# Decoder layer on one core: the turning of k moved from TensorE to VectorE and a copy within SBUF, and the chunk products regrouped

**Profiler page.** The page is one execution under the profiler, slowest core; times in us unless marked ns, Lnnn a source line. Parts: engine busy times, 40 slices in busy tenths (PEclk is TensorE's granted clock), DMA queues, the critical chain, the costliest instruction groups (busy, mean ns, idle before and its releaser), DMA issues.

```text
span 616.6 us, 11857 instructions
## 1 busy us (share of the span) xinstructions
PE 599.8 (97%) x4353; PEld 361.6 (59%) x4353; DVE 435.5 (71%) x779; ACT 223.2 (36%) x442; POOL 339.2 (55%) x345
## 2 busy tenths in 40 slices
PE   5999999999999999999999999999999999999996
PEld 4776687677876787667555444454444544444443
DVE  4858867787777866888976976878567686564434
ACT  6443430343124331448736611257202563023310
POOL 4169685869659675766655574442424433246333
PEclk9999999999999999999999999999999999999999
DMA  7703212241213312622352846328453150510001
GB/s 206 204 19 105 86 53 103 65 139 34 79 57 102 102 34 103 165 94 53 104 86 44 154 80 147 142 42 156 75 103 135 33 120 15 105 55 31 0 1 69
DMA packets 128753, 53.94 MB, mean 87 GB/s; under 512 B 97360, under 2 KB 112720, under 8 KB 128720
## 3 DMA queue, kind: packets, MB, share of 16 engines
q1 hardware_dynamic: 127520, 52.99, 33.5%
q10 hardware_dynamic: 1200, 0.53, 0.3%
HBM read 38.82 MB, written 14.68 MB: 87 GB/s over the span
## 4 chain that ended last, share of the span: by engine, by line
PE 86%; DVE 6%; ACT 4%; POOL 1%; issue 1%; DMA 1%; DVEq 0%; POOLq 0%; ACTq 0%
PE bank L945 23%; PE bank L1527 14%; PE bank L959 13%; PE bank L858 8%; PE bank L1538 7%; PE bank L1625 6%; PE bank L1487 3%; PE bank L1563 3%; PE bank L1492 2%; PE bank L1508 2%; PE bank L1547 1%; PE bank L1573 1%; PE bank L1590 1%; PE bank L1583 1%; DVE fu L1149 1%
## 5 line engine op out<-in xcount | busy, mean ns | idle before, releaser
L945 PE MATMUL bank<-x2t_hi,wgu 128*128 128x512 f16 x384 | 145.7, 379 | 0.9 <-DVE fu L1149 0.9
L945 PE MATMUL bank<-x2t_lo,wgu 128*128 128x512 f16 x384 | 145.5, 379 | 0.0
L716 POOL TENSOR_TENSOR fu_lo<-fu,fu_hi 128x512 f16<-128x512 f32 x48 | 57.2, 1192 | 102.4 <-ACT fu_hi L821 102.3
L959 PE MATMUL bank<-wdn,fu_hi 128*128 128x512 bf16 (+2 forms) x204 | 73.6, 367 | 0.7 <-POOL wdn L720 0.7
L959 PE MATMUL bank<-wdn,fu_lo 128*128 128x512 bf16 (+2 forms) x204 | 73.5, 366 | 0.0
L1365 POOL TENSOR_TENSOR rs<-ss_e,neg_half 128x16 f32<-128x16 f32 x16 | 48.5, 3033 | 40.5 <-DVE ss_e L1763 40.5
L945 PEld LDWEIGHTS bank<-x2t_hi,wgu 128*128 128x128 f16 x384 | 37.5, 98 | 48.9 <-DVE fu L1149 2.7
L827 ACT ACTIVATE th<-bank,tanh_scale 128x512 f32<-128x512 f32 x48 | 32.8, 683 | 86.2 <-PE bank L945 86.2
L945 PEld LDWEIGHTS bank<-x2t_lo,wgu 128*128 128x128 f16 x384 | 37.6, 98 | 43.6
L1342 POOL TENSOR_TENSOR raw<-raw,magic 128x512 f32<-128x512 f32 x36 | 50.6, 1406 | 15.2 <-DVE magic L1706 15.2
L1144 DVE SCALAR_TENSOR_TENSOR tu<-th,bank 128x512 f32<-128x512 f32 x48 | 32.7, 682 | 19.6 <-ACT th L827 19.5
(11 more groups left out here) (223 smaller groups left out, 1388.8 us busy)
## 6 DMA issues: line engine op xcount, KB each, us to landing
xy<-in_x_dram SPq DMA_DIRECT2D x32, 256.0 KB, 4.3
x_scratch<-xy SPq DMA_DIRECT2D x16, 256.0 KB, 3.2
x1n<-x_scratch SPq DMA_DIRECT2D x16, 256.0 KB, 4.0
out_dram<-y SPq DMA_DIRECT2D x15, 256.0 KB, 2.0
raw<-in_L_ffn_gate_w_dram SPq DMA_DIRECT2D x12, 256.0 KB, 2.7
raw<-in_L_ffn_up_w_dram SPq DMA_DIRECT2D x12, 256.0 KB, 2.9
raw<-in_L_ffn_down_w_dram SPq DMA_DIRECT2D x12, 256.0 KB, 2.6
x1b<-x_scratch SPq DMA_DIRECT2D x48, 64.0 KB, 2.3
```

The source lines that it names most:

```text
L716: nc.gpsimd.tensor_tensor(fu_lo[:, f, :], fu[:, f % 2, :], fu_hi[:, f, :], ALU.subtract).then_inc(flo_done, 1)
L945: mm = nc.tensor.matmul(bank[first_bank + f % 2][:], wgu[:, w, k, f * P:(f + 1) * P], xt[:, k, :], start=(k + q == 0), stop=(k == K - 1 an ...
L959: mm = nc.tensor.matmul(bank[4 + t % 2 + h][:, cols], fa[:, f, t * P:(t + 1) * P], wdn[:, f, cols], start=(f + q == 0), stop=(f == FT - 1 ...
```

**Old kernel.**

| what | value |
|---|---|
| time, median of 3 runs | 618.53 us (618.19 to 620.19) |
| the profiled execution | 618.54 us, span 616.6 us |
| granted TensorE clock, mean | 0.998 |
| PE (TensorE matmul) busy | 599.8 us, 97% of the span |
| PEld (TensorE weight load) busy | 361.6 us, 59% |
| DVE (VectorE) busy | 435.5 us, 71% |
| ACT (ScalarE) busy | 223.2 us, 36% |
| POOL (GpSimd) busy | 339.2 us, 55% |
| share of PE in the chain that ended last | 86% |

**Computes.**

```python
def step(S, inp):
    qb, kb, vb = inp
    scores = jnp.einsum('bchd,bshd->bhcs', qb, kb) * D[None]
    o_intra = jnp.einsum('bhcs,bshd->bchd', scores, vb)
    o_inter = jnp.einsum('bchd,bhde->bche', qb, S) * q_decay[None, :, :, None]
    S_new = chunk_decay[None, :, None, None] * S + jnp.einsum('bshd,bshe->bhde', kb * k_decay[None, :, :, None], vb)
    return (S_new, o_intra + o_inter)
...
q = jax.nn.silu(jnp.einsum('bnd,de->bne', x, Wq).reshape(b, n, H, hd))
k = jax.nn.silu(jnp.einsum('bnd,de->bne', x, Wk).reshape(b, n, H, hd))
v = jax.nn.silu(jnp.einsum('bnd,de->bne', x, Wv).reshape(b, n, H, hd))
o, _ = lightning_attn(q, k, v, log_decay)
```

**Patch.** The identity products on TensorE are dropped. VectorE turns k in blocks of 32 by 32, taking every fourth row of the sequence into one block, so that in the result `kt` one partition holds four neighbouring rows of the sequence. Four copies within SBUF, one for each head and issued by SyncE, spread them over 128 partitions (`kn`). ScalarE scales `kn` in place, in a stage of its own ("k_scale"). On SyncE the loads of the raw weight pieces now stand behind these copies. In PSUM bank 5 one use for each group falls away.

The order changes too. The state product comes behind the next group's k and behind the weight preparation of its group; all four chunks of "values" are followed by the gate product and then by the twelve products with the state together ("inter", chunks 1 to 3, four heads each).

```diff
-B5_USES = 1 + 3 * G
+B5_USES = 1 + 2 * G
...
-            kn = s1("kn", [P, C - 1, P])
+
+            kn = s1("kn", [P, J, C - 1, HD])
...
+            kt = s1("kt", [P, HD // 8, C - 1, HD])
...
-                    st += [("q_decay",) + later, ("state", b, g)]
+                    st += [("q_decay",) + later, ("k_scale", b, g)]
                     if g == 0:
                         st.append(("prep", b, 0))
                     if g in (1, 3):
                         st.append(("prep", b, (2, 5)[g // 2]))
-                    st.append(("k",) + later)
+                    st += [("k",) + later, ("state", b, g)]
+                    x_step = g == G - 2 and nb is not None
                     if g >= 1:
                         st.append(("turned_back", b, g - 1))
+                    raw_pieces = [("raw", b, r + 2) for r in ((), (1, 2), (3,), (4, 5))[g]]
+                    if not x_step:
+                        st += [("k_turn",) + later] + raw_pieces
                     for c in range(C):
                         if g == G - 2 and nb is not None:
                             st.append(("x", nb, c))
                         st.append(("values", b, g, c))
                         if c == 1:
-                            st.append(("gate", b, g))
+                            if x_step:
+                                st += [("k_turn",) + later] + raw_pieces
                         if c == 1 and g >= 1:
                             st.append(("ot", b, g - 1))
-                    st += [("gated", b, g), ("k_turned",) + later, ("norm_factors", b, g), ("prep", b, (1, 3, 4, 6)[g])]
+                    st += [("gate", b, g), ("inter", b, g), ("gated", b, g), ("norm_factors", b, g), ("prep", b, (1, 3, 4, 6)[g])]
...
+                    elif name == "k_turn":
+
+                        g = a[0]
+                        sp.wait_ge(kt_done, b * G + g + 1)
+                        for j in range(J):
+                            sp.dma_start(kn[:, j, :, :].rearrange("p c e -> p (c e)"),
+                                         kt[j * HD:(j + 1) * HD, :, :, :].rearrange("a r c e -> a (r c e)")
+                                         ).then_inc(kn_moved, 16)
...
-                    elif name == "k_turned":
-                        act.wait_ge(b5_ps, b5_result(b, b5_use("kn", a[0])))
-                        if isinstance(b, int) and b == 0 and a[0] == 0:
+                    elif name == "k_scale":
+                        g = a[0]
+                        act.wait_ge(kn_moved, 16 + 16 * J * (b * G + g + 1))
+                        if isinstance(b, int) and b == 0 and g == 0:
                             act.wait_ge(tables_done, 1)
-                        turned = bank[5][:, 0:(C - 1) * P].rearrange("p (c s) -> p c s", c=C - 1)
                         for j in range(J):
-                            h = a[0] * J + j
-                            r = slice(j * HD, (j + 1) * HD)
-                            mm = nc.scalar.activation(kn[:, :, r], turned[:, :, r], ACT.Identity,
+                            h = g * J + j
+                            mm = nc.scalar.activation(kn[:, j, :, :], kn[:, j, :, :], ACT.Identity,
                                                       scale=kdec_t[:, h:h + 1])
-                        mm.then_inc(b5_done, 1)
+                        mm.then_inc(kn_done, 1)
...
-                    if c == 1:
+
+                    if c == C - 1:
                         pe.wait_ge(qd_ready, b * G + g + 1)
                         pe.wait_ge(b5_done, b5_read(b, b5_use("state", g)))
...
-                    if c >= 1:
+                    if c == 0:
+                        mm.then_inc(pv_done, 1)
+
+                def inter(b, g):
+                    for c in range(1, C):
+                        span = slice(c * P, (c + 1) * P)
                         for j in range(J):
                             r = slice(j * HD, (j + 1) * HD)
                             mm = nc.tensor.matmul(bank[4][r, span], state[r, c - 1, :], qd[r, g % 2, c - 1, :],
                                                   start=False, stop=True, skip_group_check=True)
-                    mm.then_inc(pv_done, 1)
+                        mm.then_inc(pv_done, 1)
...
-                    elif name == "k_turned":
-                        g = a[0]
-                        pe.wait_ge(qkv_done, qkv_read(b, pa_use("k", g)))
-                        pe.wait_ge(b5_done, b5_free(b, b5_use("kn", g)))
-                        for c in range(C - 1):
-                            mm = nc.tensor.transpose(bank[5][:, c * P:(c + 1) * P], kf[:, c * P:(c + 1) * P], ident[:])
-                        mm.then_inc(b5_ps, 1)
...
                         pe.wait_ge(b5_done, b5_free(b, b5_use("state", g)))
+                        pe.wait_ge(kn_done, b * G + g + 1)
...
+                    elif name == "k_turn":
+                        g = a[0]
+                        dve.wait_ge(qkv_done, qkv_read(b, pa_use("k", g)))
+                        dve.wait_ge(kn_moved, 16 + 16 * J * (b * G + g))
+                        nc.vector.transpose(kt[:].rearrange("p r c e -> p c r e"),
+                                            kf[:, 0:(C - 1) * P].rearrange("p (c a r) -> p c r a", c=C - 1, r=HD // 8)
+                                            ).then_inc(kt_done, 1)
```

More of the change, by code:

```diff
@@ L207, in build @@
             state_step, ogt_ready, sq_ready = sem("state_step"), sem("ogt_ready"), sem("sq_ready")
+            kt_done, kn_moved, kn_done = sem("kt_done"), sem("kn_moved"), sem("kn_done")
             ss_summed, ss_done, rs_ready = sem("ss_summed"), sem("ss_done"), sem("rs_ready")
@@ L236, in build @@
             SC_BANK = (2, 3, 6, 7)
-            B5_ORDER = [("kn", 0), ("g1", 0), ("state", 0), ("gate", 0)]
-            for g in range(1, G):
-                B5_ORDER += [("kn", g), ("state", g), ("gate", g)]
+            B5_ORDER = [("g1", 0)]
+            for g in range(G):
+                B5_ORDER += [("state", g), ("gate", g)]
             def b5_use(name, g):
@@ L303, in first_batch_start @@
                         ("q", 0, 0), ("k", 0, 0), ("setup", 0, 4), ("v", 0, 0), ("v", 0, 1), ("setup", 0, 5),
-                        ("k_turned", 0, 0), ("q_decay", 0, 0), ("v", 0, 2), ("v", 0, 3), ("g1", 0), ("wo", 0),
+                        ("k_turn", 0, 0), ("raw", 0, 2), ("q_decay", 0, 0), ("v", 0, 2), ("v", 0, 3), ("g1", 0), ("wo", 0),
                         ("tables", 0)]
@@ L313, in last_batch @@
                 weights = st.index(("k", b, g - 1)) + 1
-                loads = st.index(("k", b, g)) + 1
+                loads = st.index(("k_turn", b, g)) + 1
                 ctx = st.index(("values", b, g - 1, 1))
@@ L317, in last_batch @@
                     ("X", "loads")] + st[loads:ctx] + [("X", "ctx")] + st[ctx:] + [
-                    ("scores", b, g), ("probs", b, g), ("norm_factors", b, g - 1), ("X", "qk_hi"), ("state", b, g), ("X", "qk_lo"),
-                    ("prep", b, 4), ("values", b, g, 0), ("values", b, g, 1), ("gate", b, g), ("X", "en", 0, 1),
+                    ("scores", b, g), ("probs", b, g), ("k_scale", b, g), ("X", "qk_hi"), ("state", b, g), ("norm_factors", b, g - 1), ("X", "qk_lo"),
+                    ("prep", b, 4), ("values", b, g, 0), ("values", b, g, 1), ("values", b, g, 2), ("values", b, g, 3), ("gate", b, g),
+                    ("X", "en", 0, 1),
                     ("turned_back", b, g - 1), ("ot_hi", b, g - 1), ("X", "soft", 0, 1), ("ot_lo", b, g - 1),
-                    ("X", "x1t", 0, 1), ("values", b, g, 2), ("values", b, g, 3), ("gated", b, g), ("X", "squares", 0),
+                    ("X", "x1t", 0, 1), ("inter", b, g), ("gated", b, g), ("X", "squares", 0),
                     ("X", "x1t_lo", 0, 1), ("X", "en", 2, 3), ("norm_factors", b, g), ("prep", b, 5), ("out_part", b, 0),
@@ L1265, in stage @@
                         load_raw(b, 1)
-                        load_raw(b, 2)
+                    elif name == "raw":
+                        load_raw(b, a[0])
                     elif name == "prep":
-                        if 1 <= a[0] < PREP - 2:
+                        if a[0] == PREP - 3 or isinstance(b, int) and a[0] in (4, 5):
                             load_raw(b, a[0] + 2)
@@ L1437, in stage @@
                             act.wait_ge(sc_ps, m)
+                            act.wait_ge(kt_done, m)
                         nc.scalar.activation(dst, bank[n % 2][:], ACT.Silu).then_inc(qkv_done, 1)
@@ L1567, in stage @@
                         values(b, *a)
-                    elif name == "k_turned":
-                        g = a[0]
-                        pe.wait_ge(qkv_done, qkv_read(b, pa_use("k", g)))
-                        pe.wait_ge(b5_done, b5_free(b, b5_use("kn", g)))
-                        for c in range(C - 1):
-                            mm = nc.tensor.transpose(bank[5][:, c * P:(c + 1) * P], kf[:, c * P:(c + 1) * P], ident[:])
-                        mm.then_inc(b5_ps, 1)
```

(5 more changed lines are left out.)

**Outcome.** Change in run time: +0.97%.

The changed kernel takes 624.68 us, median of 6 runs (624.08 to 626.37); the kernel before, in the same sessions, 618.69 us (618.19 to 620.19, 6 runs). The ratio is 1.0097, 95% interval 1.0085 to 1.0108: slower by 6 us. The forecast was 612.5 us, range 606.5 to 617.5. The two profiled executions took 618.54 and 625.35 us, so their traces differ by 7 us and not by 6.

The account below looks back on a forecast made before the run. TensorE, busy 97% of the span, was taken to bound the attention as long as VectorE keeps up. Gross gain about 12 us less 6 us of stalls for the states gives 6 us net: 612.5 us, range 606.5 to 617.5.

Parts of the forecast that it names:

- what TensorE no longer does (12 us): TensorE's stream: dropped identity products, 5 to 8 us, plus regrouping, 5 to 6 us; gross gain about 12 us.
- waits for the states (5 to 6 us): TensorE at "inter": state sums, now behind weight preparation, come late in groups 1 and 3; 5 to 6 us over the batches.
- the copies have a whole group of time to land: Copies of k after its turning: a whole group to land, so no cost was put into the sum.
- the turning of k was to cost VectorE little: VectorE: turning k, 0.6 to 1 us, mostly fills the 0.70 us it waited for ScalarE before ot_lo.
- The gross gain: TensorE, all groups: identity products removed and small products regrouped, together about 12 us before what is given back.
- the regrouping with the new order: TensorE: six blocks of small products merged into two save 0.3 to 0.4 us a group, 5 to 6 us in all.
- the identity products: TensorE: sixteen blocks removed, 0.3 to 0.5 us each, 5 to 8 us in all.
- The stall of 1.3 us in group 3: TensorE reaches "inter" at about 142.3 us, states ready only near 143.6 us: some 1.3 us of stall.
- that of 0.4 us in group 1: TensorE ahead of "inter" in group 1: a stall for the states of perhaps 0.4 us.
- none in group 0: TensorE ahead of "inter": no stall for the states in groups 0 and 2.
- The way that the prediction named to the other side: Strided turning far over 1 us, VectorE behind, output product waits for ot_lo every batch: about 621 us; slower had chance 0.09.

**Why the prediction was wrong.**

The forecast was 6 us faster, 612.5 us; measured is 6 us slower, 624.68 us. It weighed what TensorE no longer does (12 us) against waits for the states (5 to 6 us), and took the rest as free. A middle batch is one of the two between the first and the last of the four sequences.

**The main cause of the loss: the copies of k within SBUF are issued by SyncE, whose program order puts them in line with its other loads.** The prediction's step "the copies have a whole group of time to land" is the one that failed first: it gave the copies no place in SyncE's queue, and the weight pieces none behind them. It holds in the middle batches, where no wait for a moved k is seen. In group 1 of the last batch k was turned at 243.42 us, its copies were issued only from 251.54 us on, behind a weight piece and the first loads of the cross-attention, and TensorE stood for 5.58 us. The queue also works the other way round: the weight pieces now stand behind the copies, each set of which takes about 2.5 us or more to issue, and VectorE, which prepares the pieces ahead of the next scores, waits for them for 5.6 us in all, where the kernel before shows no such wait.

That this is the cause is shown by putting it right step by step. With the copies of that group ahead of the first loads the kernel took 623.24 us; with the state sums there also ahead of VectorE's work on the cross-attention weights 622.02 us; with the first weight piece also ahead of the copies in every group 619.41 us; with the other loads of the last batch also behind the copies 618.13 us. That is 6.5 us less than the changed kernel, and the whole loss; 5.3 us of it came with the three steps on SyncE (1.4, 2.6 and 1.3 us) and 1.2 us with the one on the order of VectorE and TensorE. The executions of the first two of these kernels overlap (621.68 to 623.59 and 621.47 to 622.69 us), so how those 2.6 us divide between them is not shown. All of the change's arithmetic was still in the last kernel: only the places of loads, and in the last batch of state sums, scales and cross-attention weights, were altered. The same moves were not tried without the copies. The Trainium skill, DMA: Bandwidth & Descriptors, section "Anatomy of one DMA", gives a fixed cost of about 2.0 us for a DMA on GpSimd's path. The copies here, of 48 KB each, go by SyncE, which is another path, and land in a median of 2.0 us, about the same; no run here tries them on GpSimd's. The time that counted was ahead of that, in the queue.

**The queue explains why the kernel got slower, but only half of why the forecast was missed.** With all four steps the kernel is still 5.6 us above the forecast of 612.5. A second step failed as well: the turning of k was to cost VectorE little, so that it keeps up with the shorter stream on TensorE, and it did not keep up. With all of the new order but k still turned on TensorE, a middle batch took 67.5 us, 1.0 us of it waits; the changed kernel takes 67.6 us, 3.4 us of it waits. So the 2.3 us that the dropped identity products freed in a batch came back whole as waits for VectorE. With the first weight piece ahead of the copies a middle batch took 67.0 us with 2.8 us of waits left, for the states and the turned x, and no run that moved loads took these away.

**No single wait was worth its length.** Taking the 5.58 us away alone gained 1.4 us, since the state sums were held at the same place by VectorE's wait for the scales, and TensorE stood 4.54 us for them. Filling the wait with 24 unused products kept the clock at full speed there and brought the next scores 2.15 us forward, and the kernel took 625.38 us all the same: TensorE then waited 3.24 us for a VectorE that waited 2.90 us for a weight piece, and the clock fell after that wait instead, to 0.72.

**The gross gain was judged rightly, or a little low.** The forecast was 12 us over 16 groups, 0.75 us for each. A middle batch takes 67.6 us from scores to scores where it took 68.1, and holds 3.4 us of new waits, so 3.9 us left its stream, 0.97 us for a group. Worked out from the batch times less their waits, the regrouping with the new order is 1.6 us of that, 0.4 us for a group as forecast (0.3 to 0.4), and the identity products are 2.3 us, 0.56 us for a group, where the forecast had 0.3 to 0.5. The Trainium skill, TensorEngine Tiling (Array Packing), section "Key Properties", says that a change of tiling mode drains TensorE. The trace fits that, though it shows only the time and no drain: four small products alone take 0.35 us and the twelve with the state together 0.79 us, against 1.05 us for three lone blocks. The regrouping needs the other part, though: the regrouping alone, with k still turned on TensorE, took 619.65 us and gained nothing, because the identity products then waited some 0.8 us in two groups of each batch for the PSUM bank that the later gate held.

**The waits for the states were foreseen, but too small, and others were not foreseen.** The stall of 1.3 us in group 3 was measured at 1.11 us, that of 0.4 us in group 1 at 0.78 us, none in group 0 at 0.23 us. The wait stands ahead of the fourth chunk of the scores' products with v, not ahead of the products with the state as the prediction had it, so neither that chunk nor the gate product covers it. Not foreseen were 0.75 us for the scores times their decay and 0.49 us for the turned x in group 2. Together that is 3.4 us for a middle batch, where the prediction had 1.7, and 1.7 for each of four batches is 6.8 us and not the 5 to 6 us that it put into its sum. The net gain there is 0.5 us for a batch and not 3.0 - 1.7 = 1.3.

**The later state product has a price of its own.** The kernel before with the regrouping and the later state product, but without any copy, took 621.58 us, 1.9 us more than with the regrouping alone, mostly in one wait of 2.52 us in the last batch, where the state sums fall behind VectorE's work on the cross-attention weights. The prediction looked at a middle batch and took the last one to be like it. The copies, with the identity products gone in exchange, then add the other 3.1 us up to 624.68. Moving the weight preparation behind the state sums, which looks like the remedy, made it far worse, 635.5 us: the waits for the states fell to 0.23 us, but VectorE came to turning k 3 us later in group 1 (12.1 us after the scores instead of 9.1), the copies waited for that and a weight piece stood behind the copies, and TensorE waited up to 2.9 us for the scores times their decay.

**The turning of k on VectorE took as long as expected, but only part of it was free.** It took 0.86 us, strides included, against an estimate of 0.6 to 1 us. VectorE's waits for ScalarE ahead of splitting the output, which the prediction wanted it to fill, fell from 11.8 to 3.4 us over the kernel; the 16 turnings take 13.8 us, so more than half found room there. The rest is work on an engine that TensorE now waits for; how much of the waits comes from it is not shown by a run that changes it alone. The way that the prediction named to the other side, a turning far slower than 1 us, did not happen; the loss came by another way.

Partly open is the way from the last scores to the feed-forward network, where the changed kernel needs 43.6 us and the kernel before 41.5. With the regrouping alone it was 41.3 us, and with all of the new order but no copies 42.8, with the same wait of 1.2 us for VectorE as in the changed kernel, so some 1.3 of the 2.0 us come with the later state product. The other 0.7 us come with the copies; TensorE waits 0.65 us there for the scaled k. The four steps left it between 42.9 and 44.0 us, so the last kernel made up for it elsewhere.

**What to carry to other kernels.**

When a transfer is put into a kernel whose loads all go through one issuing engine, write down that engine's queue for every stage, the first and the last above all, with the issue time of each entry: both the new transfer's place behind what is there and what now stands behind it count. A middle iteration doesn't tell: here it was 0.5 us faster for a batch, and one group of the last batch lost 7.4 us. Work taken from the busiest engine is a gain only as far as the engine that feeds it is early: here 2.3 us less on TensorE in a batch became 2.4 us more of waiting. And where several waits end close together, taking away the longest gives only the distance to the next one, so follow the chain on all engines before a wait's length is booked as gain.

**What the runs showed of the hardware.**

- A copy within SBUF of 48 KB takes SyncE 0.60 us (median of 64; 0.54 to 1.25) just to issue, and 2.0 us to land; a set of four holds its queue for 2.5 us in most groups and up to 3.7 in the runs here. A load of a 256 KB weight piece is issued in about 0.35 us.
- After 5.58 us of waiting TensorE's granted clock was 0.50 in the next window of 6 us, 1.2 GHz, and the scores ran 2.09 us where they take 1.17. With the same wait filled with products it was 1.00, and it fell to 0.72 after a later wait of 3.24 us. The end of the kernel moved by less than a microsecond between the two, against the expectation of 2 to 2.5 us. Shorter waits were followed by a lower clock too: 0.63 (256 to 260 us) after one of 2.52 us, in the kernel with the new order and no copies, and 0.66 (262 to 267 us) after waits of 0.91 and 1.09 us, in the last of the four steps.
